# FFN1 in half blocks of 256 columns over all eight row tiles; LN2 transposed by TensorE, LN3 by DMA; six attention banks

### What is the reference?

```python
# x: (8192, 4096) f32, 1024 rows a core; weights: 4096 x 4096
w   = qweight(int32, groups of 128) * scales + scaled_zeros     # (O, I)
x   = x + 0.5 * (layernorm(x) @ w.T + bias)                     # LN1, FFN1
att = (w1 @ w2.T) * sparse_mask                                 # "gen": band of 400 columns per 128 rows
x   = x + gelu(layernorm(x) @ att + b2)                         # LN2, attention
x   = x + 0.5 * (layernorm(x) @ w.T + bias)                     # LN3, FFN2, the same w
```

### What was edited?

FFN1's first seven blocks become 14 half blocks (h) of 256 columns. A 1 MB piece now holds eight chunks of 256 columns, four pieces make a half block, and all eight tiles use a piece before the next is taken; two tiles share a PSUM bank. `wring` has eight places. One gen comes in the middle of a half block and one or two at its end, none in the 14th. VectorE evicts 256 columns at a time; ScalarE's squares and the store of x1 follow once a whole block. `xpc` has 12 places instead of four. The eighth block of FFN1 and FFN2 keep 512 columns, each step of eight chunks being filled by two dequantized pieces. LN2's rows are transposed by TensorE into PSUM and copied to `hT` by VectorE and ScalarE; LN3's still by DMA. Attention uses six banks in turn, GELU of a tile runs for all eight banks, and its squares are taken after them in two instructions of 2,048 columns. A row's load is split in two, the last stored 512 columns coming later.

```diff
-            def slots(name, blk, ob, js, first, last, chunks=(0, NC), lnl=None):
...
-                for c in range(*chunks):
-                    m = 8 * blk + c // 4
-                    if first and c % 4 == 0:
-                        t.wait_ge(dq, m + 1)
-                    for k, j in enumerate(js):
-                        ins = t.matmul(psb[gs[k] % 4][:], hTc(j, c), wch(m, c % 4),
-                                       start=False, stop=(c == NC - 1))
...
+            def f1_chunks(h, g, j):
+
+                o = (j % 2) * 256
+                for cc in range(8):
+                    ins = t.matmul(psb[j // 2][:, o:o + 256], hTc(j, 8 * g + cc),
+                                   w1ch(4 * h + g, cc), start=False,
+                                   stop=(g == 3 and cc == 7 and j % 2 == 1))
+                if g == 3 and j % 2 == 1:
+                    ins.then_inc(pe_f1, 1)
+
+            def f1_half(h):
+                for g in range(4):
+                    t.wait_ge(dq, 4 * h + g + 1)
+                    for j in range(NJ):
...
+                        f1_chunks(h, g, j)
+                    if g == 1 and h in GEN_MID:
+                        gen(GEN_MID[h])
+                for S in GEN_END.get(h, []):
+                    gen(S)
...
             def attention(j):
-                h_ready(2, j)
+                t.wait_ge(ev_d, 16 + 2 * (j + 1))
+                t.wait_ge(ev_a, 16 + 2 * (j + 1))
                 for b in range(8):
-                    g = GID["at", j, b]
-                    open_group(g, b2_bf, b, ones_bf)
+                    tail_open(("a", j, b), b2_bf, b, ones_bf)
+                    bank = tail_bank(TAIL["a", j, b])
...
-            slots("f1", 7, 7, (0,), True, False)
-            slots("f1", 7, 7, (1,), False, False)
+            for h in range(NH):
+                f1_half(h)
+            last_block((0,), first=True)
+            last_block((1,))
+            transposes(2, 0)
             t.wait_ge(at_ld, 16)
-            attention(0)
-            for j in range(1, 5):
-                slots("f1", 7, 7, (j + 1,), False, False)
+            for j in range(6):
+                transposes(2, j + 1)
                 attention(j)
-            slots("f1", 7, 7, (6, 7), False, True)
-            attention(5)
+                last_block((j + 2,), last=(j == 5))
+            transposes(2, 7)
             attention(6)
             attention(7)
...
+            def evict_f1(h):
+                for k in range(4):
+                    v.wait_ge(pe_f1, f1_bank_count(h, k))
+                    for j in (2 * k, 2 * k + 1):
+                        n = 8 * (h // 2) + j
...
+                        ins = v.scalar_tensor_tensor(
+                            x, psb[k][:, o:o + 256], 1.0, x, op0=ALU.mult, op1=ALU.add,
+                            accum_out=sums[:, 8 + 15 * j + h:9 + 15 * j + h])
+                    ins.then_inc(dv_f1, 1)
...
+            for h in range(1, NH):
+
+                evict_f1(h - 1)
+                dequant(4 * h + 2)
+                for S in GEN_END.get(h - 1, []):
+                    mask_gen(S)
+                dequant(4 * h + 3)
+                if h in GEN_MID:
+                    mask_gen(GEN_MID[h])
+                dequant(4 * h + 4)
+                dequant(4 * h + 5)
+            evict_f1(NH - 1)
+            for m in range(NP1 + 2, NP1 + 8):
+                dequant(m)
+            evict_last(0)
             ln_front(2, 0)
             ln_norm_row(2, 0)
...
+            evict_t(2, 0)
+            ln_norm_row(2, 1)
+            for j in range(6):
+                evict_t(2, j + 1)
                 add_gelu(j)
+                evict_last(j + 2)
+                ln_front(2, j + 2)
+                ln_norm_row(2, j + 2)
                 ln_front(3, j)
                 ln_norm_row(3, j)
...
```

More of the change, by code:

```diff
@@ L22 @@
 ATW = 400
-WR = 9
 QR = 2
 W2R = 5
-XR = 4
 YR = 8
[L31 to L36, removed]
+NH = 14
+NX = 12
+NP1 = 4 * NH
+GEN_MID = {}
+GEN_END = {}
 _s = 3
[L38 to L41, removed]
+for _h in range(13):
+    GEN_MID[_h] = _s
+    GEN_END[_h] = list(range(_s + 1, _s + (3 if _h in (2, 5, 8) else 2)))
+    _s += 1 + len(GEN_END[_h])
 assert _s == 32
[L45 to L59, removed]
+XPLACE = [0, 1, 2, 0, 1, 2, 1, 2]
+XNTH = [XPLACE[:_j].count(XPLACE[_j]) for _j in range(NJ)]
 LNS = {}
@@ L64, with f1_bank_count, at_count, f2_count @@
     LNS[1, _j] = len(LNS)
-for _k in [(2, 0), (2, 1), (3, 0), (2, 2), (3, 1), (2, 3), (3, 2), (2, 4), (3, 3), (2, 5), (3, 4),
-           (2, 6), (2, 7), (3, 5), (3, 6), (3, 7)]:
+for _k in [(2, 0), (2, 1)] + [_q for _j in range(6) for _q in ((2, _j + 2), (3, _j))] + [(3, 6), (3, 7)]:
     LNS[_k] = len(LNS)
[L68 to L93, removed]
+def f1_bank_count(h, k):
+    return 4 * h + k + 1
+def at_count(j, b):
+    return 8 * j + b + 1
+def f2_count(ob, j):
+    return 8 * ob + j + 1
+TAIL = {}
+for _k, _j in [("s", 0), ("s", 1)] + [_q for _j in range(6) for _q in (("a", _j), ("s", _j + 2))] + [
+        ("a", 6), ("a", 7)]:
+    for _b in range(8 if _k == "a" else 1):
+        TAIL[_k, _j, _b] = len(TAIL)
 def at_parts(b):
@@ L180, in build_nc @@
     w_rel = sem1("w_rel")
[L181 to L182 removed]
+    pe_f1 = sem1("pe_f1")
+    dv_f1 = sem1("dv_f1")
+    pe_tl = sem1("pe_tl")
+    dv_tl = sem1("dv_tl")
+    pe_f2 = sem1("pe_f2")
+    dv_f2 = sem1("dv_f2")
     pe_gen = sem1("pe_gen")
@@ L271, in q_load, with sz_load @@
                     sync.wait_ge(dq, m - QR + 1)
+                n = m
+                if m >= NP1:
+                    ob, r = divmod(m - NP1, 8)
+                    n = (2 * ((ob + 7) % 8) + r % 2) * 4 + r // 2
                 sync.dma_start(out=qring[:, (m % QR) * 2048:(m % QR) * 2048 + 2048],
[L273 to L279, removed]
+                               in_=qw[n]).then_inc(q_ld[m % QR], 16)
+            def sz_load(i):
+                half = i % 2
+                if 2 <= i <= NH + 1:
+                    sync.wait_ge(dq, 4 * (i - 1))
+                elif i > NH + 1:
+                    sync.wait_ge(dq, NP1 + 8 * ((i - NH) // 2))
+                for t_sb, src in ((s_sb, scal), (z_sb, zer)):
+                    sync.dma_start(out=t_sb[:, half * 256:half * 256 + 256],
+                                   in_=src[(i % 16) // 2][:, half * 256:half * 256 + 256]
+                                   ).then_inc(sz_ld[half], 16)
             def xrow_load(j):
@@ new lines, in x_load, with row_load @@
+                sync.dma_start(out=xpc[n % NX][:],
+                               in_=xn[j * 128:(j + 1) * 128, ob * 512:(ob + 1) * 512]
+                               ).then_inc(xp_ld[n % NX], 16)
+            def row_load(j, part):
+                to = row[:, (j % 3) * D:(j % 3) * D + D]
+                rows = slice(j * 128, (j + 1) * 128)
+                if part == 0:
+                    n = 8 * 5 + j
+                    sync.wait_ge(st_x1[n % NX], 16 * (n // NX + 1))
+                    if j == 0:
+                        sync.wait_ge(pe_gen, 32)
+                    elif j == 1:
+                        sync.wait_ge(dv_gen, 32)
+                        for k in range(2):
+                            sync.wait_ge(st_at[k], 16 * 16)
+                        sync.wait_ge(ac_sq1, 48)
+                        for n in range(8, NX):
+                            sync.wait_ge(st_x1[n], 16 * 4)
+                    elif j == 2:
+                        sync.wait_ge(ac_sq1, 56)
+                        for n in range(8):
+                            sync.wait_ge(st_x1[n], 16 * 5)
+                    else:
+                        sync.wait_ge(st_x2[j % 3], 16 * (j // 3))
+                        sync.wait_ge(ln_norm, LNS[3, j - 3] + 1)
+                        sync.wait_ge(ac_sq3, 2 * (j - 2))
+                    sync.dma_start(out=to[:, 0:3072], in_=x1_d[rows, 0:3072]
+                                   ).then_inc(row_ld[j % 3], 16)
+                    sync.dma_start(out=to[:, 3584:D], in_=xn[rows, 3584:D]
+                                   ).then_inc(row_ld[j % 3], 16)
+                else:
+                    n = 8 * 6 + j
+                    sync.wait_ge(st_x1[n % NX], 16 * (n // NX + 1))
+                    sync.dma_start(out=to[:, 3072:3584], in_=x1_d[rows, 3072:3584]
+                                   ).then_inc(row_ld[j % 3], 16)
@@ L329, in y_load @@
-                if ob == 0:
-                    sync.wait_ge(st_x2[j % 3], 16 * (j // 3 + 1))
-                sync.dma_start(out=ypc[:, (n % YR) * 512:(n % YR) * 512 + 512],
+                if ob > 0:
+                    sync.wait_ge(st_y[j], 16 * ob)
+                else:
+                    sync.wait_ge(st_x2[j % 3], 16 * (j // 3 + 1))
+                    if j == 0:
+                        sync.wait_ge(st_x2[2], 32)
+                        sync.wait_ge(ln_norm, LNS[3, 5] + 1)
+                        sync.wait_ge(ac_sq3, 12)
@@ L346, in _ @@
             xrow_load(6)
+            sz_load(1)
```

(205 more changed lines are left out.)

479 lines of the change are left out of this document (187 added, 292 removed).

### Where does the old version spend its time?

One profiled execution on the slowest core, in us unless ns is written; L12 is line 12 of the kernel. 1 busy time (PEld: TensorE's weight loads), 2 busy tenths in 40 slices (PEclk: granted clock), 3 DMA queues, 4 the chain that ended last, 5 costly groups with the idle time before them and its releaser, 6 DMA issues.

```text
span 1656.4 us, 17471 instructions; the slowest of 8 cores (1637.6 to 1656.4 us)
## 1 busy us (share of the span) xinstructions
PE 1300.3 (79%) x6325; PEld 612.8 (37%) x6432; DVE 810.0 (49%) x779; ACT 223.4 (13%) x407; POOL 61.6 (4%) x117
## 2 busy tenths in 40 slices
PE   1126993985968949869689558888799979999999
PEld 1124541542533515325235224433334434444444
DVE  2446125245244252362443545545657786767651
ACT  4553000000100000000000036545000000000000
POOL 2000000000000100000000000000000000000000
PEclk9757996997978969969879858775889989999999
DMA  9998996895997978969967869966766777675751
GB/s 243 253 264 208 199 203 198 195 212 191 213 220 178 226 222 192 217 192 212 212 185 204 275 196 272 291 170 187 231 227 196 261 243 233 219 257 199 248 175 51
DMA packets 146323, 354.94 MB, mean 214 GB/s; under 512 B 75520, under 2 KB 80528, under 8 KB 118592
## 3 DMA queue, kind: packets, MB, share of 16 engines
q1 hardware_dynamic: 109824, 224.42, 44.2%
q0 software_dynamic: 13376, 77.88, 27.1%
q10 hardware_dynamic: 23040, 51.52, 8.3%
HBM read 353.57 MB, written 51.51 MB: 245 GB/s over the span
## 4 chain that ended last, share of the span: by engine, by line
PE 44%; DMA 31%; DVE 13%; issue 6%; ACT 4%; SPq 2%; DVEq 0%; ACTq 0%
PE psb L517 15%; DMA qring<-qw 13%; PE psb L583 9%; DMA x_d<-xpc 8%; DVE qring L656 6%; PE psg L537 6%; DMA xrow<-xp 5%; PE psg L583 4%; PE ptr L583 4%; DVE wring L667 4%; PE psb L551 3%; DMA hT<-hrow 2%; PE psb L500 2%; DMA row<-xn 1%; ACT hrow L875 1%
## 5 line engine op out<-in xcount | busy, mean ns | idle before, releaser
L517 PE MATMUL psb<-wring,hT 128*128 128x512 bf16 x1984 | 496.3, 408 | 165.4 <-DVE wring L667 158.5
L656 DVE TENSOR_TENSOR qring<-qring,s_sb 128x2048 f32<-128x2048 int32 x128 | 292.9, 2288 | 350.7 <-DMA qring<-qw 233.3
L517 PEld LDWEIGHTS psb<-wring,hT 128*128 128x128 bf16 x2048 | 205.3, 103 | 454.2 <-issue 251.5
L667 DVE TENSOR_TENSOR wring<-qring,z_sb 128x2048 bf16<-128x2048 f32 x128 | 293.5, 2293 | 22.2 <-DVE qring L656 21.3
L583 PE MATMUL psb<-wring,hT 128*128 128x512 bf16 x1004 | 243.1, 390 | 8.2 <-DVE wring L667 6.7
L537 PE MATMUL psg<-w2t,w1t 128*128 128x400 bf16 (+4 forms) x1408 | 179.6, 288 | 0.0
L583 PEld LDWEIGHTS psb<-wring,hT 128*128 128x128 bf16 x1024 | 99.0, 99 | 133.7 <-issue 23.9
L537 PEld LDWEIGHTS psg<-w2t,w1t 128*128 128x128 bf16 x1408 | 125.1, 99 | 54.6 <-issue 3.7
L899 ACT ACTIVATE junk<-xpc 128x512 bf16<-128x512 f32 x56 | 35.3, 630 | 719.5 <-DVE xpc L732 716.9
L583 PE MATMUL psg<-wring,hT 128*128 128x512 bf16 x500 | 122.1, 381 | 0.5
L583 PE MATMUL ptr<-wring,hT 128*128 128x512 bf16 x501 | 120.7, 379 | 0.6 <-issue 0.2
(11 more groups left out here) (56 smaller groups left out, 460.2 us busy)
## 6 DMA issues: line engine op xcount, KB each, us to landing
qring<-qw SPq DMA_DIRECT2D x128, 1024.0 KB, 7.0
w1t<-w POOLq DMA_DIRECT2D x32, 1024.0 KB, 20.9
w2t<-w POOLq DMA_DIRECT2D x32, 1024.0 KB, 13.1
xrow<-xp SPq DMA_DIRECT2D x8, 2048.0 KB, 29.8
x_d<-row ACTq DMA_DIRECT2D x8, 2048.0 KB, 7.7
ypc<-x_d SPq DMA_DIRECT2D x64, 256.0 KB, 7.7
y_out<-ypc ACTq DMA_DIRECT2D x64, 256.0 KB, 6.9
xpc<-xn SPq DMA_DIRECT2D x56, 256.0 KB, 12.9
```

The lines of the kernel that those rows point to most:

```text
L517: ins = t.matmul(psb[gs[k] % 4][:], hTc(j, c), wch(m, c % 4), start=False, stop=(c == NC - 1))
L656: v.tensor_tensor(qf, qi, s_sb[:].unsqueeze(1).to_broadcast([128, 4, 512]), op=ALU.mult).then_inc(dq_mul, 1)
L667: v.tensor_tensor(wring[:, w0:w0 + 2048].rearrange("p (c o) -> p c o", o=512), qf, z_sb[:].unsqueeze(1).to_broadcast([128, 4, 512]), op=AL ...
```

### How fast was the old version?

| what | us |
|---|---|
| measured, median of 3 runs (range) | 1678.28 (1669.69 to 1683.04) |
| profiled execution: time / span of the core shown | 1658.11 / 1656.4 |
| TensorE busy / VectorE busy / ScalarE busy | 1300.3 / 810.0 / 223.4 |
| FFN1, its first seven blocks with gen (timeline of TensorE) | 159.16 to 916.13 |
| TensorE idle ahead of FFN1's matmuls (L517) for VectorE's `wring` (L667), in 187 to 935 us | 158.5 |
| VectorE idle ahead of the dequantizing multiply (L656) for the DMA of `qring`, in 187 to 935 us | 178.0 |
| stage 935 to 1170 us: TensorE / VectorE / ScalarE busy of 235 | 185.13 / 114.37 / 104.50 |
| the same stage: TensorE idle for `hT` from LN2's first DMA transpose | 25.2 |
| the same stage: granted clock of TensorE, DMA share | 0.72, 0.87 |
| stage 1170 to 1656 us (FFN2): TensorE busy of 486, granted clock, DMA share | 457.67, 0.97, 0.63 |

### Did it help?

The edit cost 4.6% of the run time.

The changed kernel is slower: a median of 1759.2 us, and 1.046 times the kernel before, 95% interval 1.0403 to 1.0516.

A forecast was written before the change was run, and what follows sets the result against it. With TensorE's dequantizing wait gone, DMA engines were to bound FFN1 (about 95 us back, less some 10) and TensorE still FFN2, the tail about even: 1678 - 85 = 1593; predicted 1592 us, range 1552 to 1634.

The forecast's parts named there:

- The first term: FFN1 with gen: dequantizing wait removed, DMA engines next; gives back about 95 us, less some 10 us for uneven waits.
- the second: Tail: about even, the 25.2 us first DMA transpose gone and DMA relieved, against transposing taken over by three engines.
- the third: FFN2: stays bound by TensorE, with no change in the sum.
- a chain of small steps per tile: Tail: TensorE, VectorE and ScalarE take over LN2's transposing; no separate size, tail expected near even.
- the dequantizing wait of 158.5 us: FFN1: TensorE waits about 6.5 us for the next dequantized piece at block starts, 158.5 us in all; the change removes it.
- The way to the other side that was named: Weight load per 256 columns stays exposed, about 100 ns for 3,584 matmuls, about 1850 us; slower by over 1% given 0.03.
- the six dequantizations: Tail's opening: attention's start still waits for six dequantizations and LN2's first row; no size given.

### Why was the prediction wrong?

The prediction was 1592 us, faster by 5%; the kernel became slower, 1.046 times the time before. Its sum had three terms, FFN1 85 us shorter, tail even, FFN2 even. (1678 - 85 is 1593; the 1592 is the same to a microsecond.) The profiled executions differ by 88 us the other way. Of the 173 us between the two, 110 lie in the tail (15 in its opening, 95 from the first attention on) and 58 in FFN1. The first term was at least three times too large, the second should have been a loss, the third held in the slowest cores (508.1 and 509.6 us; by the medians of the eight cores FFN2 got 12 us shorter).

**Main cause: the order of TensorE's work in the tail.** The prediction put the tail at nothing: the 25.2 us for LN2's first DMA transpose would go and DMA would get relief, and against that three engines would take over the transposing "on a chain of small steps per tile". The 25.2 us did go, but the chain got no price, and its place in TensorE's order was not followed. That is the step that failed. The change put the transposes of tile j+1's normalised row ahead of attention of tile j, directly behind the block of FFN1 that this row needs. Matmuls run in the order in which they are written, so TensorE stood for about 7.7 us per tile until VectorE and ScalarE had evicted that block, taken its statistics and normalised it, and 4.1 us more for the copies, while attention of tile j was ready to run. The period of a tile went from 22.3 to 38.4 us, and the stretch from the first attention to FFN2 from 177.5 to 272.9 us. With the transposes moved behind attention, and nothing else, the ratio fell from 1.046 to 1.0045 (1.0011 to 1.0078) and the stretch to 213.8 us. With LN2's rows transposed by DMA again in the changed kernel it was 1.0107. So the place cost the time; that the transposing itself costs nothing is not shown, because that run brought a wait of its own, 62.1 us of VectorE's for row loads queued behind the transposes. In the kernel before, LN2 of a tile had attention and another tile's block to hide behind. The Trainium skill, "TensorE: Matmul & The Clock Gate", section "Step-by-step: what each phase is for", says that only weight loads are pulled ahead and that matmuls stay in program order; the trace agrees, with 7.91 us of idle ahead of a transpose while the next attention was ready.

**The order also lowered the clock.** The prediction had no term for this. In the tail after the change the granted clock was 0.63, TensorE was busy for 190.8 us and attention of a tile took 15.7 us; with the transposes moved and the same work the clock was 0.80, TensorE was busy for 152.3 us, and attention, its wait taken off, took 10.4 us. So of the 10 us per tile that the move gave back about 4 were idle time and most of the rest was the lower of TensorE's two levels, 1.2 instead of 2.4 GHz, at which a bank's opening takes 0.60 instead of 0.38 us.

**The rest of the tail: the order on ScalarE and VectorE.** The change gathers the GELUs of a tile and puts its squares and LN3 behind LN2 of the tile two further on, where the kernel before has them ahead of it; so the next tile's GELUs begin late and TensorE waits ahead of the seventh bank, in spite of six banks instead of four. With squares and LN3 moved ahead, on top of the first move, that wait fell from 54.7 to 28.8 us, the stretch from 213.8 to 188.2 us and the ratio to 0.9921 (0.9888 to 0.9953). With both orders mended the stretch is 10.7 us longer than in the kernel before, so some 85 of its 95 us were order. What the last 10.7 us are was not tested.

**FFN1: the mechanism was right, the size was not.** The prediction let the dequantizing wait of 158.5 us go and let the DMA engines set the new pace: 631 us of packets at a share of 0.97, a gain of 95 us, 10 us taken off for uneven waits. The wait did go (14.1 us of it were left), and FFN1 took 730.3 us instead of 757.0, a gain of 26.7 us (15.6 us by the medians of the eight cores). Two sizes were off. The packets of the same three queues took 667 us (0.914 of 730.3), not 631. The 631 had been read from 187 to 935 us, which leaves out the first 28 us of FFN1; over its own 757 us they were 642 us (0.848 of it). On top come the attention weights and the first rows (3.2 and 3.6 MB), which the kernel before loads after FFN1 and the changed one within it. And the share came to 0.92 and not 0.97, in part because the queue holds the loads of x behind weight pieces that wait for VectorE; VectorE idled 102.5 us for x and TensorE 76.4 us for its banks. With these loads queued earlier the ratio was 1.0314 instead of 1.046 and FFN1 took 716.0 us; VectorE's wait for weight pieces grew from 155.1 to 204.3 us in exchange. That the transfers themselves set what is left is argued from this exchange; no run took bytes away.

**The way to the other side that was named did not happen.** It was an exposed weight load of about 100 ns for each of the 3,584 narrower matmuls. 128 matmuls of 256 columns took 14.14 us, 110 ns each, against 13.99 us for a pair's 64 of 512 columns.

**Still open.** From the end of the 14 half blocks to the first attention the changed kernel takes 69.8 us, before 54.7, although the 25.2 us for the DMA transpose are gone. TensorE waits 36.9 us there for the last block's weights, before 10.9. VectorE dequantizes six pieces in a row in it (904.41 to 937.82 us), after its last evictions of FFN1 and after 11.70 us of waiting for the first of them. SyncE's queue waits from 850 to 960 us only for VectorE to dequantize earlier pieces (65.3 us). The prediction named the six dequantizations and put no price on them. No run moved them, so the cause stays open.

### What carries over to other kernels?

Before work is moved to an in-order engine, follow one item from the instruction that makes it to the first one that waits for it, and count what stands between them in the engine's order; an instruction placed one step too early stops all that is behind it, however much room the engines' busy times show. A stage in which every engine has room can be bound by such a chain; its time is then the chain's length per item, not the busiest engine's sum. When a wait of the pacing engine is removed and the transfers come next, take their packets' time over the whole stretch that is meant, and look in the queue's order for loads that stand behind pieces which wait.

### What did the runs show of the hardware that was not expected?

Narrow matmuls with a weight load each ran at the rate of wide ones: 110 ns for 256 columns (128 of them in 14.14 us) against 219 ns for 512 (64 in 13.99 us), 0.43 ns per column in both. The Trainium skill, "TensorE: Matmul & The Clock Gate", section "Back-to-back issue gap", gives N / 2.4 + 2.5 ns for an isolated gap, an estimate of 109.2 ns at 256 columns; the measured 110 agrees. For a stream of matmuls with weight loads, which this is, the same section gives 131 ns at 512 columns; the measured 219 ns does not agree, and the measurement decides.

A wait of a few microseconds per tile cost more than itself. With 12 us of idle in a tile of 38 the granted clock of the tail was 0.63; with 8 us in 28.4 it was 0.80; with 3.9 us (3.34 and 0.52) in 24.4 it was 0.83. The amount of idle alone does not set the clock, though: in the kernel before TensorE idled only 24 of the tail's 177 us, and its granted clock there was 0.72. What made that one low stays open.

Doubling the landing time of transfers hardly changed their price: the weight pieces landed in 15.2 us (median) in FFN1 after the change, 7.9 us before, while a MB on their queue took 3.21 us of the engines (0.330 * 730.3 / 75.14) against 3.12 (0.301 * 757.0 / 73.14). On the cast queue, which lands w1 in 27.2 instead of 20.9 us, a MB took 5.91 against 5.81 us.
